# Moving the clears of an expert layer's accumulators, and working on its sums by pairs of token tiles

**Profiler page.** The page is one execution under the profiler, slowest core; times in us unless marked ns, Lnnn a source line. Parts: engine busy times, 40 slices in busy tenths (PEclk is TensorE's granted clock), DMA queues, the critical chain, the costliest instruction groups (busy, mean ns, idle before and its releaser), DMA issues.

```text
span 756.8 us, 14754 instructions
## 1 busy us (share of the span) xinstructions
PE 623.9 (82%) x4452; PEld 323.1 (43%) x4452; DVE 504.6 (67%) x1471; ACT 398.1 (53%) x730; POOL 257.1 (34%) x217
## 2 busy tenths in 40 slices
PE   4886689987960678898999999999879948999980
PEld 2443455544530333333333444444345625556550
DVE  6787786544445987889897878765375625555552
ACT  6465465544431747564666666777663324555530
POOL 2576056767561513000000000000017725666661
PEclk9997799999985679999999999999979969999995
DMA  5599756676553000000000000000004434666756
GB/s 179 148 310 369 236 113 110 108 157 150 93 72 115 1 1 1 0 2 1 1 1 1 1 1 1 2 1 2 1 1 147 169 103 73 109 111 116 119 84 182
DMA packets 54715, 64.16 MB, mean 85 GB/s; under 512 B 5616, under 2 KB 48624, under 8 KB 54640
## 3 DMA queue, kind: packets, MB, share of 16 engines
q0 software_dynamic: 16608, 21.31, 17.2%
q1 hardware_dynamic: 30688, 31.02, 13.6%
q10 hardware_dynamic: 7344, 10.88, 4.7%
HBM read 31.49 MB, written 31.70 MB: 83 GB/s over the span
## 4 chain that ended last, share of the span: by engine, by line
PE 48%; DMA 20%; DVE 10%; issue 9%; POOL 6%; ACT 5%; SPq 1%; ACTq 0%; POOLq 0%; DVEq 0%
DMA acc_dram<-R 11%; PE psum L1141 10%; PE psum L1371 9%; PE psum L1355 8%; PE psum L1344 8%; POOL xg_dram L583 4%; DMA kT<-w_dram 4%; DMA R<-xg_dram 4%; PE psum L1342 2%; PE psum L1358 2%; DVE m_part L1090 2%; PE psum L1189 2%; DMA R<-acc_dram 2%; DVE W_ex L933 1%; PE psum L1212 1%
## 5 line engine op out<-in xcount | busy, mean ns | idle before, releaser
L1090 DVE TENSOR_REDUCE m_part<-psum 128x1 f32<-128x512 f32 (+3 forms) x384 | 188.0, 549 | 42.4 <-PE psum L1344 40.0
L594 POOL DMA_INDIRECT acc_dram<-R x94 | 147.8, 1573 | 128.5 <-DVE R L991 88.2
L768 ACT ACTIVATE R<-psum 128x1024 f32<-128x1024 f32 x144 | 141.6, 1024 | 68.2 <-PE psum L1355 45.8
L1141 PE MATMUL psum<-W_ex,R 128*128 x564 | 104.9, 323 | 11.7 <-issue 9.1
L1344 PE MATMUL psum<-kT,qTs 128*128 128x512 f16 (+3 forms) x384 | 106.3, 336 | 1.0 <-DVE m_part L1090 0.6
L573 POOL TENSOR_TENSOR R<-R 128x256 f16<-128x256 f32 x12 | 7.9, 686 | 259.9 <-ACT R L655 259.9
L1355 PE MATMUL psum<-qTs,kT 128*128 128x512 f16 x288 | 90.5, 384 | 2.6 <-ACT qTs L761 2.6
L583 POOL DMA_INDIRECT xg_dram<-R,o_tok x64 | 69.7, 1090 | 47.8 <-DVE o_tok L896 28.9
L696 ACT ACTIVATE R<-psum 128x512 f16<-128x512 f16 x94 | 55.8, 595 | 52.1 <-PE psum L1189 51.9
L964 DVE SCALAR_TENSOR_TENSOR R<-psum,R 128x176 f32<-128x176 f32 x94 | 32.1, 341 | 73.3 <-ACT R L703 73.3
L1371 PE MATMUL psum<-R,vals 128*32 128x512 f32 x576 | 76.7, 605 | 0.0
(11 more groups left out here) (164 smaller groups left out, 930.4 us busy)
## 6 DMA issues: line engine op xcount, KB each, us to landing
R<-xg_dram SPq DMA_DIRECT2D x94, 137.0 KB, 2.5
kT<-w_dram ACTq DMA_DIRECT2D x15, 512.0 KB, 7.5
acc_dram<-rot_b SPq DMA_DIRECT2D x4, 1152.0 KB, 12.7
xg_dram<-qkv SPq DMA_DIRECT2D x33, 137.0 KB, 5.4
R<-acc_dram SPq DMA_DIRECT2D x8, 512.0 KB, 5.3
kT<-w_dram SPq DMA_DIRECT2D x4, 384.0 KB, 5.0
kT<-w_dram ACTq DMA_DIRECT2D x8, 192.0 KB, 6.1
acc_dram<-R POOLq DMA_INDIRECT x94
```

What stands on the lines that cost most here:

```text
L594: nc.gpsimd.indirect_dma_start(acc_dram[f][n % 2], bass.IndirectOffsetOnAxis(ap=row_i[:, n % 8, D + NE:D + NE + 1], axis=0), y_sb[:, n % 4 ...
L768: nc.scalar.activation(prob[:, n % 2, 2 * pair:2 * pair + 2, :].rearrange("p g n -> p (g n)"), psum[:, 1024 * pair:1024 * (pair + 1)], ACT ...
L1090: nc.vector.tensor_reduce(m_part[:, h, kc:kc + 1], ps[:, 0:n], axis=AX.X, op=ALU.max).then_inc(free_of(e), 1)
L1141: ins = nc.tensor.matmul(o, stat(a, k), mov(b, k), start=first and n == 0, stop=last and n == 3 * k_parts - 1, **kw)
```

**Starting point.**

| what | before |
| --- | --- |
| device time, median of 3 runs | 758.47 us (757.76 to 761.0) |
| profiled execution: its time, span of its trace | 758.67 us, 756.8 us |
| 44 to 75 us: DMA engines' share, rate, TensorE busy | 1.06, 344 GB/s, 22.84 us of 31 |
| 75 to 100 us | 0.63, 206 GB/s, 17.21 us of 25 |
| 150 to 175 us | 0.78, 184 GB/s, 20.22 us of 25 |
| 256 to 540 us (attention) | 0.00, 1 GB/s, 267.55 us of 284 |
| first expert layer: first add issued, last add landed | 99.6 us, 228.0 us |
| second expert layer: the same | 626.1 us, 743.2 us |
| clears, 4 of 1,152 KB | median 12.7 us from issue to landing |
| weight loads, 15 of 512 KB | median 7.5 us |
| loads of the sums, 8 of 512 KB | median 5.3 us |
| indirect scatters of rows, 64 | mean 1090 ns on GpSimd, which is done with the first 32 at 71.8 us |

**Reference program.**

```python
def ffn(x):                      # H, E, I, Is = 256, 16, 176, 704; silu(g) * u after each first product
    shared = silu_and_mul(x @ shared_gate_up_w.T) @ shared_down_w.T * sigmoid(x @ sgate_w.T)
    topk_w, topk_ids = jax.lax.top_k(softmax(x @ gate_w.T), 4)
    for e in range(E):
        coef = jnp.sum(jnp.where(topk_ids == e, topk_w, 0.0), axis=-1)
        acc = acc + (silu_and_mul(x @ w13[e].T) @ w2[e].T) * coef[:, None]
    return shared + acc

x = x + 0.5 * ffn(layernorm(x))
x = x + attention(layernorm(x))  # 32 query heads, 8 key heads of width 8, causal
x = x + 0.5 * ffn(layernorm(x))
```

**Patch.** The first accumulators are cleared behind the token loads of tiles 3 and 4. The second ones are cleared in four half-width transfers during the attention, each behind a step of it, from a zero tile in `ex`. The last 48 rows of the down weights are loaded once and copied twice by ScalarE instead of loaded twice. Sums, combines, the norm before the attention and the stores go by pairs of token tiles. GpSimd's memset of `qaug` stands between the second and the third of its low parts.

```diff
--- before.py
+++ after.py
         def loads_up_to(j):
 
-            return sum(2 if jobs[i][0] == "B" else 1 for i in range(j % NST, j + 1, NST))
+            return j // NST + 1
...
-            rows, off = (P, OFF_A) if kind == "A" else (64 + FB, OFF_B)
-            return [(W_ex[0:rows, NG_E * i:NG_E * (i + 1), off + part * D:off + (part + 1) * D],
-                     src[0:rows].rearrange("p (e n) -> p e n", e=NG_E))]
+            off = OFF_A if kind == "A" else OFF_B
+            at = [(0, P)] if kind == "A" else [(0, 64)] if part else [(0, 64), (64, FB)]
+            return [(W_ex[r:r + rows, NG_E * i:NG_E * (i + 1), off + part * D:off + (part + 1) * D],
+                     src[0:rows].rearrange("p (e n) -> p e n", e=NG_E)) for r, rows in at]
...
                 else:
                     eng.dma_start(to[0:FB], rows[P:FE]).then_inc(done, 16)
-                    eng.dma_start(to[64:64 + FB], rows[P:FE]).then_inc(done, 16)
...
-            def clear(f, a):
-                sp.dma_start(acc_dram[f][a].rearrange("(t p) d -> p t d", p=P),
-                             zeros.unsqueeze(1).to_broadcast([P, TT + 1, D])).then_inc(s_zero[f], 16)
+            def clear_first(a):
+                sp.dma_start(acc_dram[0][a].rearrange("(t p) d -> p t d", p=P),
+                             zeros.unsqueeze(1).to_broadcast([P, TT + 1, D])).then_inc(s_zero[0], 16)
+
+            def clear_second(i):
+
+                a, half = i // 2, slice(i % 2 * P, (i % 2 + 1) * P)
+                sp.wait_ge(s_m, 2 * i + 1)
+                sp.dma_start(acc_dram[1][a][:, half].rearrange("(t p) d -> p t d", p=P),
+                             zeros2.unsqueeze(1).to_broadcast([P, TT + 1, P])).then_inc(s_zero[1], 16)
 
             def load_sums(f):
                 for n in (f * NX + NX - 2, f * NX + NX - 1):
                     sp.wait_ge(s_add[n % 2], adds_up_to(n))
-                for h in range(2):
+                for g in range(NP):
                     for a in range(2):
-                        rows = acc_dram[f][a][h * CH:(h + 1) * CH, :].rearrange("(t p) d -> p t d", p=P)
-                        sp.dma_start(acc[:, a, h * TPC:(h + 1) * TPC, :], rows).then_inc(s_acc[h], 16)
+                        rows = acc_dram[f][a][g * 2 * P:(g + 1) * 2 * P, :].rearrange("(t p) d -> p t d", p=P)
+                        sp.dma_start(acc[:, a, 2 * g:2 * g + 2, :], rows).then_inc(s_acc[g], 16)
...
             fill_pads(0)
-            for a in range(2):
-                clear(0, a)
             ov = out.rearrange("(t p) d -> p t d", p=P)
             for f in range(2):
                 if f:
+                    sp.wait_ge(s_zero_src, 1)
+                    for i in range(4):
+                        clear_second(i)
                     fill_pads(f)
                 for s in range(NX):
                     load_tokens(f, s)
-                    if f == 0 and s in (26, 32):
-                        clear(1, s // 32)
+                    if f == 0 and s in (3, 4):
+                        clear_first(s - 3)
                 load_sums(f)
-            for h in range(2):
-                half = slice(h * TPC, (h + 1) * TPC)
-                sp.wait_ge(s_comb, 2 + h + 1)
-                sp.dma_start(ov[:, half, :], x_res[:, half, :]).then_inc(s_out, 16)
-            sp.wait_ge(s_out, 32)
+            for g in range(NP):
+                pair = slice(2 * g, 2 * g + 2)
+                sp.wait_ge(s_comb, NP + g + 1)
+                sp.dma_start(ov[:, pair, :], x_res[:, pair, :]).then_inc(s_out, 16)
+            sp.wait_ge(s_out, 16 * NP)
...
+                elif s == 30:
+                    nc.gpsimd.memset(zeros2, 0.0).then_inc(s_zero_src, 1)
...
                 for t in range(TPC):
+                    if r == 1 and t == 2:
+                        pool.wait_ge(s_comb, NP)
+                        nc.gpsimd.memset(qaug[:, :, :, 24:32], 0.0).then_inc(s_ready, 1)
                     pool.wait_ge(s_xh, r * TT + t + 1)
...
-            pool.wait_ge(s_comb, 2)
-            nc.gpsimd.memset(qaug[:, :, :, 24:32], 0.0).then_inc(s_ready, 1)
             low_parts(1)
...
+                if r == 1:
+                    for g in range(NP):
+                        combine(0, g)
+                        statistics(g)
+                        if g:
+                            normalise(2 * g - 2)
+                            normalise(2 * g - 1)
+                    normalise(TT - 2)
+                    for t in range(TPC, TT - 1):
+                        low_part(t)
+                        if t == TPC:
+                            normalise(TT - 1)
+                    low_part(TT - 1)
+                    return
...
+            def combine(f, g):
+                pair = slice(2 * g, 2 * g + 2)
+                dve.wait_ge(s_acc[g], 32 * (f + 1))
+                link(nc.vector.tensor_tensor(x_res[:, pair, :], x_res[:, pair, :], acc[:, 0, pair, :], ALU.add))
+                nc.vector.tensor_tensor(x_res[:, pair, :], x_res[:, pair, :], acc[:, 1, pair, :],
                                         ALU.add).then_inc(s_comb, 1)
...
```

More of the change, by code:

```diff
@@ L34 @@
 TPC = TT // NC
+NP = TT // 2
 NH, NKV, HD = 32, 8, 8
@@ L49 @@
 AHEAD = 1
+LN_TILES = (TPC, 2, TT)
+LN_BASE = (0, 2, 6)
 RINGED = ("pj", "kx", "q1", "m", "q2", "f1", "f2b", "f3")
@@ L290, in build @@
         ex = sb("ex", [P, TT, NG], F32)
+        zeros2 = ex[:, :, :].rearrange("p t n -> p (t n)")[:, 0:P]
         den = sb("den", [P, TT, 2], F32)
@@ L356, in build @@
         s_add = [sem(f"s_add{i}") for i in range(2)]
-        s_acc = [sem(f"s_acc{h}") for h in range(2)]
+        s_acc = [sem(f"s_acc{g}") for g in range(NP)]
+        s_zero_src = sem("s_zero_src")
         s_comb = sem("s_comb")
@@ L590, in add_up @@
                 if s == 0:
-                    pool.wait_ge(s_zero[f], 32)
+                    pool.wait_ge(s_zero[f], 64 if f else 32)
                 if n >= 2:
@@ L647, in layer_norm, with deviation @@
             def layer_norm(r):
[L648 to L651, removed]
+                def deviation(g):
+                    act.wait_ge(s_var, LN_BASE[r] + g + 1)
+                    part = slice(g * LN_TILES[r], (g + 1) * LN_TILES[r])
+                    nc.scalar.activation(sd[:, part], mv[:, part, 1], ACT.Sqrt).then_inc(s_sd, 1)
                 def high_part(t):
@@ L660, in evacuate @@
                     nc.scalar.activation(xT[:, :, :, t * P:(t + 1) * P], ps, ACT.Copy).then_inc(s_xT, 1)
-                deviation(0, TT if r == 2 else TPC)
+                deviation(0)
                 for t in range(TPC):
                     high_part(t)
+                    if r == 1 and t % 2:
+                        deviation(t // 2 + 1)
                 if r == 0:
@@ L668, in layer_norm @@
                     weights_high(0)
-                if r < 2:
+                if r == 0:
                     deviation(1)
@@ L674, in layer_norm @@
                         high_part(t + TPC)
+                    if r == 1 and t == 0:
+                        deviation(NP - 1)
             def silu(f, s, c):
@@ L713, in ffn @@
                 act.wait_ge(s_d, f + 1)
+                if f:
+                    act.wait_ge(s_zero[1], 64)
                 nc.scalar.activation(ex[:], lg[:], ACT.Exp).then_inc(s_ex, 1)
@@ L799, in layer_norm, with statistics @@
             def layer_norm(r):
-                def statistics(h):
-                    tiles = range(h * TPC, (h + 1) * TPC) if r < 2 else ORDER[-2:]
+                size = LN_TILES[r]
+                def statistics(g):
+                    tiles = range(g * size, (g + 1) * size) if r < 2 else ORDER[-2:]
                     for t in tiles:
@@ L805, in statistics @@
                         elif r == 1:
-                            dve.wait_ge(s_comb, h + 1)
+                            dve.wait_ge(s_comb, g + 1)
                         else:
@@ L813, in statistics @@
                     link(ins)
-                    var = mv[:, h * TPC:(h + 1) * TPC, 1] if r < 2 else mv[:, :, 1]
+                    var = mv[:, g * size:(g + 1) * size, 1]
                     nc.vector.tensor_scalar(var, var, EPS, None, ALU.add).then_inc(s_var, 1)
                 def normalise(t):
[L818 to L822, removed]
+                    if t % size == 0:
+                        g = t // size
+                        dve.wait_ge(s_sd, LN_BASE[r] + g + 1)
+                        part = slice(t, t + size)
+                        link(nc.vector.reciprocal(rs[:, part], sd[:, part]))
                     nc.vector.tensor_scalar(xn[:, t, :], x_res[:, t, :], mv[:, t, 0:1], rs[:, t:t + 1],
@@ L836, in layer_norm @@
                     normalise(t)
-                if r == 1:
-                    combine(0, 1)
-                if r < 2:
+                if r == 0:
                     statistics(1)
@@ L1043, in _ @@
             ffn(0)
-            combine(0, 0)
             layer_norm(1)
@@ L1129, in _ @@
             ffn(1)
-            combine(1, 0)
```

(3 more changed lines are left out.)

**Predicted.** Three stretches were taken to end on transfers or on work waiting for one. Terms 5 - 1 + 4 + 2.5 + 1.7 = 12.2 us took 758.5 to about 746 us, range 739 to 753.

**Outcome.** The kernel now needs 1.2% less time.

The changed kernel took 751.68 us where the kernel before took 758.37 (medians of 4 runs each); the ratio is 0.9883, 95% interval 0.9847 to 0.992. Compared again later, beside more runs of both on one chip, it took 757.89 us against 761.24: 0.9963 (0.9932 to 0.9993). Single executions of one and the same kernel lie up to some 10 us apart (before: 757.3 to 767.4 us in 31 runs). The second comparison has more of them and counts more, and the first is the luckier one; both say faster, by 3 to 9 us, where the prediction said 12.

What follows compares the result with a forecast made beforehand.

Steps and rivals of the forecast that it cites:

- the second layer's clears leaving the first expert stage: First to last add of the first layer: without these clears the stage gets 4 us shorter, of an 11 us distance.
- Under the attention: Second layer's clears, moved to where transfers run at 1 GB/s, were to cost nothing there.
- The full stretch: Between 43.7 and 73.1 us: first clears and a repeated 192 KB load leaving save 5 us, 1 taken back.
- The norm by pairs: Behind the first expert stage: first tiles normalise some 6 us sooner, but the qaug memset limits the projection's gain to 2.5.
- The end by pairs: Behind the last add: the last pair saves one add's time and part of the store, 1.7 us.
- The strongest way to the other side: First expert tiles: clears ahead of token loads hold adds back some 15 us, kernel ends at 762; chance of slower 0.03.

**Why the prediction was right in its direction and too large in its sum.**

The main cause of the gain is the second layer's clears leaving the first expert stage. Moved alone they gave 759.06 us against 762.06 (ratio 0.9942, 0.9908 to 0.9975), while each of the other parts alone (first clears, down rows, pairs) was not to be told from no change (1.0016, 0.9985 and 0.9998, each with 1 inside its interval). The traces show it in its place. In the kernel before, the two clears run between the 21st and the 31st of the stage's 47 adds; these ten took 32.4 to 34.8 us in the four profiles with the clears there (before, and with one other part changed), 33.1 with the clears put back into the changed kernel, 30.7 with them alone moved, and 29.4 to 31.7 in the seven profiles, this one among them, that have them out and GpSimd's memsets still between the adds. That is some 2 to 3 us. The term was forecast at 4, and the stage as a whole got 6.6 us shorter in the first profile (124.7 to 118.1) and 5.9 in the second; what is beyond the 2 to 3 us was traced to no part. That the forecast lies between the two is in part luck. It was sized by the stage's distance to the second layer's, "where neither clears nor weight copies run"; but the second layer's stage has no memsets on GpSimd between its adds either, and these were the larger price: with them moved out of the stage as well, the same ten adds took 25.0 us where the changed kernel's two profiles had 29.4 and 30.2, and the kernel took 753.16 us (0.9872 of the kernel before, 0.9836 to 0.9907). Under the attention the clears cost nothing, as predicted: from its first rotation to the second layer's first scatter 318.4 us before and 318.3 after.

The time fell by 6.7 us in the first comparison (751.68 against 758.37) and by 3.4 in the second (757.89 against 761.24), where 12.2 were forecast. 751.68 lies in the range of 739 to 753 us, above the forecast of 746; the second ratio, applied to 758.47, would be 755.7, outside it. So it was partly luck that the first comparison fell into the range. Three terms were too large.

**The full stretch, forecast 4 us net, measured 1.7 (0.7 in the second profile).** The step that failed: a stretch in which the DMA engines are full and the chain shows three weight loads gets shorter by the bytes taken out of it. The clears weren't in the first half of that stretch: they were issued at 58.7 us, when the first of the three loads had landed (43.72 + 9.13 us) and the second was 5.3 us on its way, and from 40 to 58.7 us pad rows, weights and scatters had filled the engines without them (share 1.07). With the first clears alone moved the loads did land sooner (median 5.9 us for 8.3), but the first add came no earlier (74.5 us behind the first scatter, before 73.9) and the kernel took 763.15 us against 762.06. Load, ScalarE's copy and VectorE's copy are a ring of four buffers that also shares its engines with the shared expert: what the loads no longer took, ScalarE waited for VectorE's copies (7.5 us, before 1.1). With the copies made shorter instead, ScalarE's waits went back to the loads (9.6 us, for 4.2 in the changed kernel) and the first add came 0.8 to 2.5 us sooner. The prediction had named the copies and allowed 2.4 us of 7.4 for them; they and their hand-overs took nearly all. With the down rows alone loaded once, one profile had the first add 1.6 us sooner; but equal code differed by 3 us there, so which part brought the 1.7 us isn't shown.

**The norm by pairs, forecast 2.5 us, measured 0.3 (0.9 in the second profile).** The step that failed: GpSimd's memset of `qaug` behind all four combines was taken as the one thing left to hold the projection. With the memset put behind all low parts the first rotation, GpSimd's first instruction of the attention, came as late as before that edit, 25.7 us behind the last add. VectorE is the limit: in the changed kernel it begins 3.4 us behind the first issue of the sums' loads instead of 5.7, but its chain of combines, statistics and normalising up to the projection's bias takes 17.9 us instead of 15.9 (223.22 to 241.08, 233.74 to 249.63), since twice as many operations work on half the size, it waits 0.60 us for the second pair, and the memset holds one of its operations for 0.6 us. Only less work behind the last add helped: with one accumulator added beforehand the norm took 24.0 us.

**The end by pairs, forecast 1.7 us, measured 0.2 (0.4 in the second profile).** The step that failed: the sums were taken to land as before. Eight loads from one queue are issued over 3.97 us instead of 2.03, and the last combine ended 10.9 us behind the first issue instead of 10.3; the smaller last store gave 0.8 us back. With the finished accumulator loaded and added ahead and the other's loads spread over two queues, the end took 14.1 us instead of 16.9 to 17.1.

The strongest way to the other side, clears ahead of the token loads stalling the first tiles, didn't happen: with the clears at the start of the kernel instead, the ratio was 0.996, the same as behind the loads.

The +1.6 us of the second layer's adds in the first profile are chance, and the second comparison's smaller gain may be chance of the same kind, which isn't shown: the same code took 113.2 to 119.9 us there over fourteen profiles, longer the more often adds came in pairs and then waited for their transfers.

**What to carry to other kernels.**

Where the chain runs through a ring of buffers (load, copy, copy), a transfer taken out of it saves only as much as the next stage has slack: read the copying engines' idle time and what ends it, and count the saving only so far as nobody else's wait can take it. Look first when the transfer was issued: engines that are full before it is issued, and still full with it taken out, were not filled by it alone. Cutting work into smaller pieces pays only when the engine that does the pieces waits; count its operations and the issues on the queue first. A kernel whose stage has two rhythms needs many runs: one profile of it, or four runs, can double a gain. Compare the few instructions around the edit, here ten adds of 47, before the stage as a whole: losses elsewhere in the stage hid 5 us there.

**What the runs showed of the hardware.**

A memset on GpSimd holds up some of VectorE's operations until it ends. In the changed kernel a TENSOR_SCALAR of 128x2 elements that takes 0.17 us in the pairs before took 0.78 beneath the memset of `qaug`, and with the memset put later 1.19 us; each time it ended as the memset did:

```profile
235.21 1.80 POOL L589 MEMSET R<- 128x2048 f16 x1 [2.97 <-DVE x_res L1034]
235.97 0.25 DVE L836 BATCH_NORM_AGGREGATE mv<-st 128x2 f32<-128x6 f32 x2
236.25 0.78 DVE L839 TENSOR_SCALAR mv<-mv 128x2 f32<-128x2 f32 x1
```

235.21 + 1.80 and 236.25 + 0.78 are 237.01 and 237.03 us (in the other kernel 240.25 and 240.27), while the BATCH_NORM_AGGREGATE beneath the same memset kept its 0.25 us. The Trainium skill (SBUF — State Buffer, Who interferes with whom) states that VectorE and GpSimd share a pair of ports that one instruction holds to its end, and that `tensor_scalar` is among VectorE's operations that can want it; these rows agree.

Two loads of sums from each of two queues were issued within 1 us, four from one queue took 2.03 us and eight 3.97, about 0.5 us each: with transfers of 256 KB the issues of one queue become part of the wait.
